# A token, attention and expert tower: the convolution's taps quantized as one row, the picks and the weights of the expert sum made by GpSimd, and the calls in another order

## The diff under test

- The taps: the largest magnitude, the step and its inverse are found on the one row that holds them, without TensorE; VectorE and ScalarE split the row into two fp16 parts, which lie in row 0 of a cleared tile and are spread to 125 partitions by two half-precision products of 256 columns. The inverse of the step for the embedding is taken from the maximum itself, the factor 127/128 being applied to the table ahead of it.
- The tokens are loaded as 16 rows of 128 instead of 4 of 512, and spread by four products of 128 columns for each sequence instead of one of 512.
- The routing chain has 13 operations instead of 14: it reads `below` from SBUF, and the copy of it in PSUM is dropped. The sum of the picks, the weights `combine_y` and the fp16 parts in `cpack` are made by six GpSimd operations (`combine`) instead of five on VectorE.
- `route` and `pick_step` become one semaphore for each sequence.
- The order of the calls is another on all four engines. Of the expert and attention stages only ScalarE's middle part and GpSimd's order are shown.

```diff
+    EMB_UNIT = 128.0
+    H1_STEPS = 2 * QMAX * QMAX / EMB_UNIT
...
-        y = sb("y", [B, S], i32)
-        y_row = sb("y_row", [P, S], fp16)
+        y = sb("y", [B * J, P], i32)
+        y_row = sb("y_row", [P, P], fp16)
...
-                nc.tensor.matmul(ps_y[b % 2][0:V, :], ident16[:, b:b + 1].to_broadcast([P, V]), y_row[:, :],
-                                 start=True, stop=True).then_inc(rows_mm, 1)
-
...
+                for q in range(J):
+                    row = b * J + q
+                    last = nc.tensor.matmul(ps_y[b % 2][0:V, q * P:(q + 1) * P],
+                                            ident16[:, row:row + 1].to_broadcast([P, V]), y_row[:, :],
+                                            start=True, stop=True)
+                last.then_inc(rows_mm, 1)
+
+            def spread_conv_step():
                 pe.wait_ge(one_made, 1)
...
+                pe.wait_ge(conv_stepped, 1)
+                nc.tensor.transpose(ps_s[0][:, P:P + 1], conv_step[:, :].to_broadcast([1, P]), one[:, :])\
+                  .then_inc(conv_step_mm, 1)
+
+            def spread_taps():
+                pe.wait_ge(ident16_made, 1)
+                pe.wait_ge(taps_split, 1)
+                for part in range(2):
+                    last = nc.tensor.matmul(ps_s[1][0:V, 2 * part * D:2 * (part + 1) * D],
+                                            ident16[:, 0:1].to_broadcast([P, V]), taps[:, part, :, :],
+                                            start=True, stop=True)
+                last.then_inc(taps_mm, 1)
+
+            def spread_emb_max():
                 pe.wait_ge(ident_made, 1)
...
                 pe.wait_ge(emb_max_found, 1)
-                nc.tensor.transpose(ps_o[1][:, 0:V], emb_max[0:V, :].to_broadcast([V, P]), ident[0:V, 0:V])\
+                nc.tensor.transpose(ps_s[0][:, 0:V], emb_max[0:V, :].to_broadcast([V, P]), ident[0:V, 0:V])\
                   .then_inc(emb_max_mm, 1)
 
...
-            keep_warm(ps_b, 7)
-            turn_conv()
-            keep_warm(ps_b, 3)
-            spread_conv_max()
+            keep_warm(ps_b, 9)
+            spread_conv_step()
             keep_warm(ps_b, 1)
             spread_rows(0)
+            keep_warm(ps_b, 3)
             spread_rows(1)
-            keep_warm(ps_b, 1)
             spread_emb_max()
-            keep_warm(ps_b, 2)
             spread_taps()
             keep_warm(ps_b, 2)
             spread_rows(2)
+            spread_attn_max()
             embed(0)
...
+            def round_taps():
+                act.wait_ge(round_made, 1)
+                act.wait_ge(conv_stepped, 2)
+                nc.scalar.activation(taps_round[:, :, :], conv[:, :].rearrange("o (d k) -> o k d", k=2), ACT.Identity,
+                                     bias=rounder[:, :], scale=conv_inv[:, :]).then_inc(taps_rounded, 1)
...
-            act.dma_start(y[:, :], tokens).then_inc(y_loaded, 16)
+            act.dma_start(y[:, :], tokens.rearrange("b (q t) -> (b q) t", q=J)).then_inc(y_loaded, 16)
...
+            def conv_steps():
+                dve.wait_ge(loaded["conv"], 16)
+                link(nc.vector.tensor_reduce(conv_top[:, :], conv[:, :], AX.X, ALU.max, apply_absolute_value=True))
+                nc.vector.tensor_scalar(conv_step[:, :], conv_top[:, :], 1.0 / QMAX, None, ALU.mult)\
+                  .then_inc(conv_stepped, 1)
+                dve.wait_ge(conv_stepped, 1)
+                nc.vector.reciprocal(conv_inv[:, :], conv_step[:, :]).then_inc(conv_stepped, 1)
+
+            def split_taps():
+                by_tap = conv[:, :].rearrange("o (d k) -> o k d", k=2)
+                dve.wait_ge(conv_stepped, 2)
+                link(nc.vector.tensor_scalar(taps_coarse[:, :, :], by_tap, conv_inv[:, :], COARSE * ROUND,
+                                             ALU.mult, ALU.add))
+                dve.wait_ge(taps_cleared, 1)
+                link(nc.vector.tensor_scalar(taps[0:1, 0, :, :], taps_coarse[:, :, :], COARSE * ROUND, None,
+                                             ALU.subtract))
+                dve.wait_ge(taps_rounded, 1)
+                nc.vector.scalar_tensor_tensor(taps[0:1, 1, :, :], taps_round[:, :, :], ROUND, taps[0:1, 0, :, :],
+                                               ALU.subtract, ALU.subtract).then_inc(taps_split, 1)
+
+            def quant_emb():
+                dve.wait_ge(emb_lifted_done, 1)
+                dve.wait_ge(emb_max_mm, 1)
+                link(nc.vector.tensor_reduce(quant_top[:, :], ps_s[0][:, 0:V], AX.X, ALU.max))
+                link(nc.vector.reciprocal(quant_inv[:, :], quant_top[:, :]))
+
+            def quantize_emb():
+                link(nc.vector.tensor_scalar(emb_q[0:V, :], emb_lifted[0:V, :], quant_inv[0:V, 0:1],
+                                             ROUND / EMB_UNIT,
+                                             ALU.mult, ALU.add))
+
+            def make_h_scale():
+                link(nc.vector.tensor_scalar(quant_step[:, :], quant_top[:, :], EMB_UNIT / QMAX, None, ALU.mult))
+                dve.wait_ge(conv_step_mm, 1)
+                nc.vector.tensor_tensor(h_scale[:, :], ps_s[0][:, P:P + 1], quant_step[:, :], ALU.mult)\
+                  .then_inc(h_scaled, 1)
+
             def measure_emb():
                 dve.wait_ge(loaded["emb"], 32)
                 nc.vector.tensor_reduce(emb_max[0:V, :], emb[0:V, :], AX.X, ALU.max, apply_absolute_value=True)\
                   .then_inc(emb_max_found, 1)
-
...
+                nc.vector.tensor_scalar(emb_lifted[0:V, :], emb[0:V, :], QMAX / EMB_UNIT, None, ALU.mult)\
+                  .then_inc(emb_lifted_done, 1)
 
             def make_table():
 
                 dve.wait_ge(taps_mm, 1)
                 rows = emb_q[0:V, :].unsqueeze(1).to_broadcast([V, 2, D])
                 for part, table in enumerate((table_hi, table_lo)):
-                    taps = ps_s[1][0:V, 2 * part * D:2 * (part + 1) * D].rearrange("p (k d) -> p k d", k=2)
-                    nc.vector.scalar_tensor_tensor(table[0:V, :, :], rows, ROUND, taps, ALU.subtract, ALU.mult)\
+                    spread = ps_s[1][0:V, 2 * part * D:2 * (part + 1) * D].rearrange("p (k d) -> p k d", k=2)
+                    nc.vector.scalar_tensor_tensor(table[0:V, :, :], rows, ROUND / EMB_UNIT, spread, ALU.subtract, ALU.mult)\
                       .then_inc(table_ready, 1)
 
...
-            experts_hi(1)
+            exp(2, 0)
+            y_out(0, 0)
             combine_out(0)
             p_hi(3)
-            exp(2, 0)
             tanh(2, 2)
             tanh(2, 3)
+            exp(2, 1)
+            tanh(3, 0)
             h2_hi(1)
-            exp(2, 1)
-            y_out(0, 0)
+            y_out(0, 1)
+            tanh(3, 1)
             gate_exp(1)
-            tanh(3, 0)
-            tanh(3, 1)
             tanh(3, 2)
             exp(3, 0)
             tanh(3, 3)
             exp(3, 1)
-            y_out(0, 1)
+            y_out(0, 2)
             combine_out(1)
...
-                if n > 1 and n != 5:
-                    dve.wait_ge(route, b * ROUTE + n - 1)
+                if n > 1:
+                    dve.wait_ge(route[b], n - 1)
                 if n == 1:
 
                     dve.wait_ge(g_mm, b + 1)
...
                                                   ALU.subtract)
                 elif n == 5:
 
-                    ins = nc.vector.tensor_tensor(routed("below", b), routed("logits", b), over(top1[b][:, :]),
-                                                  ALU.subtract)
+                    ins = nc.vector.scalar_tensor_tensor(routed("rank1", b), below[b][:, :, :], 0.0,
+                                                         first_wins[:, :, :], ALU.is_equal, ALU.mult)
...
-                    ins = nc.vector.tensor_tensor(routed("pick2", b), routed("rank2", b), over(best2[b][:, :]),
+                    ins = nc.vector.tensor_tensor(pick2[b][:, :, :], routed("rank2", b), over(best2[b][:, :]),
                                                   ALU.is_equal)
...
-            def combine_weights(b, n):
-
...
+                if j == 0 and e == 0:
+                    dve.wait_ge(pick_step[b], PICK_Y)
...
+            nc.vector.memset(rounder[:, :], ROUND).then_inc(round_made, 1)
             nc.vector.memset(y_row[:, :], 0.0).then_inc(rows_cleared, 1)
+            nc.vector.memset(taps[:, :, :, :], 0.0).then_inc(taps_cleared, 1)
             nc.vector.memset(mean_of[:, :], 0.0).then_inc(mean_cleared, 1)
 
-            measure_conv()
-            quant_conv()
+            conv_steps()
+            split_taps()
             measure_emb()
-            split_taps()
+            measure_attn()
             quant_emb()
+            measure_gate()
             quantize_emb()
+            make_h_scale()
             make_table()
             one_hot(2)
...
-                nc.gpsimd.tensor_scalar(y_row[0:B, :], y[:, :], float(V - 1), -1.0, ALU.min, ALU.max)\
```

(185 more changed lines are left out.)

251 lines of the change are left out of this document (71 added, 180 removed).

## The program it belongs to

```python
# token stage: both weights are rounded to 127 steps of their largest magnitude
def fake_quant(w):
    scale = jnp.max(jnp.abs(w)) / 127.0
    return jnp.round(w / scale) * scale
e = fake_quant(emb_weight)[x]                       # x: 32 x 512 tokens, table 125 x 128
# two taps per channel, causal:
h = relu(e[t - 1] * taps[0] + e[t] * taps[1])       # taps = fake_quant(conv_weight)
# attention, scores through tanh, on the normalized h
n = layernorm(h)
h = h + softmax(tanh((n @ attention_weights) @ n.T)) @ n
# eight experts, the two best taken
n = layernorm(h)
probs = softmax(n @ gate_w + router_gamma)
rw, sel = top_k(probs, 2)
combine = sum(one_hot(sel, 8) * rw)
mod = gam[:, None, None] * (n @ expert_w + expert_b) + bet[:, None, :]
h = h + einsum("ne,end->nd", combine, mod)
```

## Baseline

| | us |
|---|---|
| time, median of 2 runs | 87.36 (86.72 to 88.01) |
| the profiled execution: time | 87.14 |
| the profiled execution: span of the slowest core (3) | 85.4 |
| spans of the eight cores | 84.2 to 85.4 |
| PE busy | 74.3 |
| VectorE (DVE) busy | 70.1 |
| ScalarE (ACT) busy | 57.4 |
| GpSimd (POOL) busy | 45.8 |

### Profiler output for the unedited kernel

How to read it: one execution, slowest core, us unless ns; L and a number is a source line. 1 busy time by engine, 2 the same in 40 slices (tenths; PEclk the granted TensorE clock), 3 DMA queues, 4 the chain that set the end, 5 groups by cost and what they waited for, 6 DMA issues and landing times.

```text
span 85.4 us, 1757 instructions; the slowest of 8 cores (84.2 to 85.4 us)
## 1 busy us (share of the span) xinstructions
PE 74.3 (87%) x498; PEld 46.6 (55%) x498; DVE 70.1 (82%) x320; ACT 57.4 (67%) x138; POOL 45.8 (54%) x107
## 2 busy tenths in 40 slices
PE   4968989999999999999999999999998998893300
PEld 3545959945457955695358696982642442330000
DVE  4278898997972687899997899999999996999950
ACT  2428343979989949996966699018899979790000
POOL 5088029415005606159420320885879998998970
PEclk9999999999999999999999999999999999999996
DMA  0303930000000000000000000000001100003033
GB/s 23 42 7 82 325 89 12 0 0 0 0 0 0 0 8 0 8 0 0 0 0 0 12 0 0 0 0 0 0 0 59 63 0 12 0 0 123 0 142 104
DMA packets 3469, 2.37 MB, mean 28 GB/s; under 512 B 482, under 2 KB 3072, under 8 KB 3460
## 3 DMA queue, kind: packets, MB, share of 16 engines
q1 hardware_dynamic: 3450, 2.25, 9.2%
q10 hardware_dynamic: 10, 0.01, 0.1%
HBM read 1.21 MB, written 1.05 MB: 26 GB/s over the span
## 4 chain that ended last, share of the span: by engine, by line
PE 50%; DVE 25%; POOL 10%; issue 4%; DMA 3%; ACT 2%; POOLq 1%; ACTq 1%; DVEq 0%
PE ps_o L561 13%; DVE acc L1276 10%; PE ps_s L544 6%; PE ps_y L628 5%; PE ps_s L522 4%; POOL half_sums L1650 4%; POOL out_sb L1666 3%; DMA y<-in_x_dram 3%; PE ps_o L491 2%; PE ps_a L506 2%; PE ps_o L470 2%; PE ps_y L460 2%; PE ps_a L531 2%; DVE acc L1265 2%; PE ps_y L378 2%
## 5 line engine op out<-in xcount | busy, mean ns | idle before, releaser
L561 PE MATMUL ps_o<-u,probs 128*128 128x129 f32 x128 | 15.5, 277 | 0.0
L561 PEld LDWEIGHTS ps_o<-u,probs 128*128 128x128 f32 x128 | 15.0, 192 | 0.9 <-ACT probs L843 0.6
L1276 DVE SCALAR_TENSOR_TENSOR acc<-ps_y,combine_y,acc 128x128 f32<-128x128 f32 x40 | 13.8, 345 | 1.1 <-PE ps_y L628 0.5
L870 ACT ACTIVATE y_odd<-ps_y,combine_y 128x128 f32<-128x128 f32 x40 | 11.4, 372 | 4.6 <-PE ps_y L628 4.5
L1650 POOL TENSOR_TENSOR half_sums<-y_odd 128x512 f32<-128x512 f32 (+1 forms) x9 | 10.3, 1147 | 4.0 <-ACT y_odd L870 4.0
L628 PE MATMUL ps_y<-expert_hi,h2T_hi 128*128 128x512 f16 x20 | 7.6, 380 | 1.9 <-DVE acc L1276 1.3
L1276 DVE SCALAR_TENSOR_TENSOR acc<-ps_s,combine_y,acc 128x128 f32<-128x128 f32 x24 | 8.3, 347 | 0.3
L843 ACT ACTIVATE probs<-th 128x1024 f32<-128x1024 f32 x8 | 8.4, 1055 | 0.2
L833 ACT ACTIVATE th<-ps_s,unscale 128x512 f32<-128x512 f32 x12 | 7.7, 683 | 0.6 <-PE ps_s L544 0.6
L628 PE MATMUL ps_y<-expert_lo,h2T_hi 128*128 128x512 f16 x20 | 7.6, 379 | 0.0
L628 PE MATMUL ps_y<-expert_hi,h2T_lo 128*128 128x512 f16 x20 | 7.6, 379 | 0.0
(11 more groups left out here) (264 smaller groups left out, 185.9 us busy)
## 6 DMA issues: line engine op xcount, KB each, us to landing
out_dram<-out_sb SPq DMA_DIRECT2D x3, 256.0 KB, 2.1
expert_w<-in_L_ffn_expert_w_dram SPq DMA_DIRECT2D x1, 512.0 KB, 4.5
beta_w<-in_L_ffn_beta_w_dram SPq DMA_DIRECT2D x1, 512.0 KB, 5.7
out_dram<-out_sb SPq DMA_DIRECT2D x2, 128.0 KB, 1.9
attn_w<-n_attention_weights_dram SPq DMA_DIRECT2D x1, 64.0 KB, 2.7
emb<-in_L_tok_emb_weight_dram SPq DMA_DIRECT2D x1, 56.0 KB
conv<-n_L_tok_conv_weight_dram ACTq DMA_DIRECT2D x1, 1.0 KB
emb<-in_L_tok_emb_weight_dram SPq DMA_DIRECT2D x1, 6.5 KB
```

The lines of the kernel that those rows point to most:

```text
L561: last = nc.tensor.matmul(o, probs[b % 2][:, t, s * P:(s + 1) * P], u1[b][:, t, 0:D + 1], start=(t == 0), stop=(t == J - 1))
L870: last = nc.scalar.activation(y_odd[i // 2 % 4][:, i % 2, n, :], y, ACT.Copy, scale=combine_y[b][:, j, HE + n:HE + n + 1])
L1276: nc.vector.scalar_tensor_tensor(acc[b][:, j, :], y_slot(b, j)[0][0][:, e * D:(e + 1) * D], combine_y[b][:, j, e:e + 1], acc[b][:, j, :], ...
```

## Measured

New time over old: 1.036, so slower.

The changed kernel took 90.52 us (median; 89.94 to 91.08) beside 88.06 us (86.72 to 88.47) for the kernel before, measured again on the same chips: ratio 1.036, 95% interval 1.028 to 1.044. It is slower by more than 2%. The profiled execution took 90.42 us; its span is 88.2 us on core 2, against 85.4. Ratios and their intervals compare only executions in the faster of the two states in which a program on eight cores can run, so they aren't the quotients of the medians; for the first four experiments, beside which the kernel before took 86.16 to 88.11 us (its two fast executions 86.16 and 87.10), none is on record.

The account below looks back on a forecast made before the run. It took VectorE and GpSimd, both almost full from 60 us on, to set the end. -0.3 - 2.4 - 0.7 + 1.0 = -2.4 us, from 87.36 to about 85.0 us; range 83.2 to 87.2 in 8 of 10 cases.

Parts of the forecast that it names:

- I charge 1.0 us for what doesn't fit: GpSimd, second half: 3.3 us more work against 2.0 us idle between 60 and 81 us and earlier odd sums; +1.0 us.
- 2.4 us less from VectorE's relief: Second half: VectorE loses six operations a sequence, 1.2 us each for sequences 2 and 3; -2.4 us.
- 0.7 us less for one finish instead of two before the last odd sum: At the end: one finish instead of two (1.46 us) in the chain before the last odd sum; -0.7 us.
- 0.3 us less at the start: First embedding product: GpSimd's token step cut from 0.61 to 0.3 us, other operations still in a row; -0.3 us.
- The strongest way to the other side: GpSimd alone sets the end: 3.3 us new work less 2.0 idle less 0.3 at the start, 1.0 us more, 88.4 us.

Follow-up runs that it names:

- the first four experiments: Kernel before with weights moved to GpSimd: 91.53 us; with the new start: 88.27. Changed kernel with weights back on VectorE: 92.35; plus GpSimd's six operations, unread: 91.55.

## Looking back

### Why the prediction was wrong

It forecast 85.0 us and faster. The changed kernel took 90.52 us, against 88.06 before: ratio 1.036 (1.028 to 1.044). The main cause is that GpSimd had no time to give. GpSimd sums experts 4 to 7 of a pair of tiles in two steps, the half sum and the odd sum, and then adds VectorE's part to them, the finish. From its first half sum to its last odd sum, the kernel before gives it a list of 29.3 us (53.56 to 82.90 us on the slowest core) in which it waits for other engines for about 1 us, and the change puts twelve more operations into it, 1.61 us for sequence 2 and 1.59 for sequence 3. Made alone in the old order of calls, the move of the weights to GpSimd took the time from 87.84 to 91.53 us and the list from 29.3 to 32.6. With VectorE keeping its work and GpSimd doing the six operations for each sequence into tiles that nobody reads, it was 91.23 beside 87.23, the list again 32.6: the load costs it, not weights that come late.

Below, a core has its tokens early when GpSimd's step that lets the token products go, `y_row`, starts by 3.4 us; on the others, the late ones, it starts at 3.9 us or after.

- **"I charge 1.0 us for what doesn't fit"** is the step that failed. It set 3.3 us of new work (twice its own 1.6 is 3.2) against 2.0 us of idle time on GpSimd between 60 and 81 us, and against odd sums of pair 0 that would start earlier. But for one wait of 0.20 us, the idle time was the gaps of 0.07 to 0.17 us between one operation and the next; the new ones brought gaps of their own. The new work of 3.20 us lengthened the list by 3.2 to 3.3 us in the old order and by 2.9 us (29.3 to 32.2) in the new one. The earlier start came to 1.2 us on the cores with early tokens (51.06 and 51.27 us, 52.22 to 52.37 before) and to 0.44 on the slowest core: there GpSimd stood idle for 4.09 and 1.00 us just before, while ScalarE's first outputs lay ready from 47.6 us, because in its written order the probabilities and weights of sequence 1 stand ahead of these sums. 2.9 less 1.2 is the 1.6 us that the early cores lost (85.8 and 86.0 us, 84.2 to 84.4 before), within 0.1 us.
- **2.4 us less from VectorE's relief** was counted in full, and at most 1.0 us of it reached the end. In the old order it was worth nothing: with the load on GpSimd the early cores took 87.9 to 88.3 us with the relief and 87.9 to 88.2 without it. In the new order they took 86.6 and 87.0 us without it, and 85.8 and 86.0 with it. Leaving out nine more routing operations of VectorE's for each of sequences 2 and 3 gained nothing: 90.70 us, and 85.6 to 86.0 us on the early cores. VectorE is the next bound, not the first: without GpSimd's late weights for sequences 2 and 3 the early cores came to 85.0 and 85.2, GpSimd waiting 1.89 us for an addition on the slowest one; with the routing out as well, to 84.2 to 84.6, nearly the 84.2 to 84.4 of the kernel before.
- **The order** was hardly costed. Weights on GpSimd in the old order cost the early cores 3.8 us, the new order and start with the weights back on VectorE 3.7 (87.9 and 88.0 us), and both together 1.6. With the weights on GpSimd the new order and start give back about 2.1 us: the list starts at 51.1 and 51.3 us instead of 52.8, and takes 32.2 us instead of 32.6. With them on VectorE the list starts earlier still, at 49.8 and 49.9 us, but takes 35.6 us, 7.1 of them waiting for other engines. The new order leaves VectorE behind: on the slowest core it has begun 12 of its 64 additions by 60 us and none between 56.2 and 61.0 us, where the old one has begun 18. So in this order VectorE needs the relief.
- **0.7 us less for one finish instead of two before the last odd sum** was no saving. GpSimd makes seven finishes in both kernels, all behind its first half sum; the others only moved forward in the same full list.
- **0.3 us less at the start** had the right sign for the operation (0.28 us on four cores and 0.38 to 0.54 on the others, instead of 0.60) and the wrong one for the kernel. On the early cores the first embedding products begin at 7.25 and 7.45 us, 7.29 to 7.45 before. Alone, the new start took 88.27 us beside 87.84. With it the tokens, now 16 rows instead of 4, land late on most cores: in the profiled executions of the seven kernels that have it on 39 of 56, in those of the three without it on 7 of 24. A late core also pays more: 88.2 us against 86.0 at most on an early one, 2.2 us, where it was 85.4 against 84.4. On the slowest core the first embedding products begin 0.18 us later than on the slowest core before, and the third group of eight a further 0.5 us later, because they run at a slower pace; with the 0.35 us behind GpSimd's list these make up most of the 1.2 us that this core lost beyond the 1.6. With the late weights and the late routing of sequences 2 and 3 left out, the slowest core still took 86.7 us, 1.3 more than before.
- **The strongest way to the other side**, that GpSimd alone sets the end at 88.4 us, named the mechanism. It still set the 2.0 us of idle time against the new work and 0.3 us of gain at the start, and it asked that late weights hold back VectorE and ScalarE, which the run with unread tiles shows isn't needed. Without both deductions, 87.36 + 3.3 = 90.7, near what was measured; but the agreement is luck, as by the cores' spans it is 1.6 us from GpSimd net of what the order gives back and 1.2 us that the slowest core loses besides, most of it at the start.

What stays open: whether it is the 16 rows that make the tokens land late on more cores or another part of the new start, why some late cores run their first products at a slower pace, and which of the order's moves gives back the time; none of these was tried by itself.

### What to carry to other kernels

Before work is given to an engine that looks idle, add up its whole list from where it becomes full to the end, gaps between dependent short operations included: twelve operations of 0.25 us, 3.2 us with their gaps, in a list that waited for others for 1 us in 29, made the list 2.9 to 3.3 us longer. Work is drained ahead only if the engine's written order lets the waiting work go first. Read the start core by core, since the slowest core sets the time: here a start that shortened the step behind the token load came with tokens that landed later on most cores.

### What the runs showed of the hardware

- **A short VectorE operation can be held for a long GpSimd one.** With the new order and the weights back on VectorE, VectorE's routing operation `ps_a<-pick,below` (128 x 32) took 1.20 us beside a half sum of 1.26 us on GpSimd: it started 0.12 us behind the half sum and ended 0.06 us behind it. It took 0.19 us where GpSimd had only operations of 0.20 to 0.25 us. It was so on all eight cores (1.20 to 1.21 us, and 0.19). Both its inputs are in SBUF since the change (`below` was read from PSUM). The changed kernel shows it at the end: the finish took 0.72 us beside a GpSimd finish of 0.72 us, and 0.29 us alone, as the timelines of VectorE and of GpSimd on core 2 show:

```profile
83.45 0.72 DVE L1276 TENSOR_TENSOR out_sb<-acc,odd_sum 128x128 f32<-128x128 f32 x1 [0.69 <-POOL odd_sum L1637]
...
85.45 0.29 DVE L1276 TENSOR_TENSOR out_sb<-acc,odd_sum 128x128 f32<-128x128 f32 x1 [0.63 <-POOL odd_sum L1637]
```

```profile
83.31 0.72 POOL L1647 TENSOR_TENSOR out_sb<-acc,odd_sum 128x256 f32<-128x256 f32 x1
```

  The Trainium skill, "SBUF — State Buffer", section "SBUF: two separate sides", says that the port pair shared by VectorE and GpSimd is an exclusive lock, kept for the whole instruction by whoever starts first, and that a VectorE operation with two SBUF inputs needs it against a GpSimd one that reads SBUF. The traces agree: 1.20 us held, 0.19 us free; 0.72 us held, 0.29 us free.
- **The same products at two paces.** Cores 2 and 0 of the changed kernel reach the first embedding products within 0.06 us of each other, after the same calls; their timelines:

```profile
8.66 1.01 PE L498 MATMUL ps_a<-table_hi,onehot 125*128 125x128 f16 x8
9.47 0.89 PE L498 MATMUL ps_a<-table_lo,onehot 125*128 125x128 f16 x8
```

```profile
8.60 0.61 PE L498 MATMUL ps_a<-table_hi,onehot 125*128 125x128 f16 x8
9.04 0.61 PE L498 MATMUL ps_a<-table_lo,onehot 125*128 125x128 f16 x8
```

  The second group of eight starts 0.81 us behind the first on core 2, 0.44 on core 0: 101 and 55 ns a product of 128 columns, close to the 1.2 and the 2.4 GHz level. The granted clock in the windows is 1.00 for both, so the pace has to be read from the products. It cost core 2 about 0.7 us, and its list on GpSimd starts 0.71 us later than that of core 0 (53.12 and 52.41 us). In the ten profiled executions a pitch of 0.80 us or more between the first two groups is found on 26 of the 46 cores with late tokens, and on none of the 34 with early ones.
